# Routing of a mixture-of-experts stage done two batches at a time beside the stage ahead of it

## The chip, the core and the metric

The kernel runs on one core of one Trainium2 chip. TensorE (PE) does the matrix products, VectorE (DVE) and ScalarE (ACT) the elementwise work, GpSimd (POOL) small elementwise work and the DMAs with computed row numbers, SyncE (SP) only issues DMAs. All of them run at once and meet at semaphores. The metric is device microseconds of one execution, median of the runs.

## What is computed

`x` is 8 batches x 256 tokens x 256 features. The first layer is a gated feed-forward with one shared and one chosen expert per batch, whose two outputs are mixed by a small gate (`_L0_cond_ref`), and then a mixture of 8 experts, two for each token:

```python
x = x + _L0_ffn_ref(_L0_cond_ref(x, ...), ...)
x = x + _L1_ffn_ref(_L1_cond_ref(x, ...), ...)
...
xn = _layernorm(x, ln_gamma, ln_beta)
logits = jnp.clip(xf @ router_w.T, -CLAMP, CLAMP)
probs = e / (jnp.sum(e, axis=-1, keepdims=True) + ROUTER_EPS)
topk_p, topk_i = jax.lax.top_k(probs, TOP_K)
for eid in range(N_EXPERTS):
    gu = xe @ gate_up_w[eid].T
    hidden = jax.nn.silu(gate) * up
    out = out + hidden @ down_w[eid].T
```

The second layer is an adapter of 256-64-256 with a layernorm (`_L1_cond_ref`) and a feed-forward on quantised values with a hidden size of 1024 (`_L1_ffn_ref`).

## The kernel before

**Stage one** (lines 261 to 790) runs the gated feed-forward. Batch `i` has 8 steps `p`, two hidden chunks of 128 each: steps 0 to 3 are the shared expert, 4 to 7 the chosen one. PE does `up(i, p)` (24 matmuls, L635 to L637), then `down(i, p - 2)` (12 matmuls, L658 to L661). ACT makes the gelu (L462) and the high half of the hidden values (L479), DVE the product `hid` (L570) and the low half (L578). Between these, ACT and DVE split the weights that arrive into two 16-bit halves (L475 and L587, nine pieces per batch, `PIECES`). `up` of a step waits for the `hid` of two steps ahead. What follows stage one is spread over the next batches (`SLOTS_OF_LAST`, `SLOTS_BEFORE`, `GATE_OF_LAST`, `GATE_BEFORE`): the mixing gate (slots 1 to 4, L505 to L528, with a power on POOL, L413), layernorm (slots 5 and 6, L532 to L541, with POOL's L417 to L427) and router logits (slots 7 and 8, PE's L682 and L689).

**Routing** (L795 to L930) is a block of its own between two barriers and works on all 2048 tokens at once: softmax, the two best experts, a running count per expert as matmuls with `upper_h` and `ones_h` (L888 to L893), and then a table that says for each of the 39 blocks of 128 slots which token lies in each slot (`blk_vals`, `onehot_slot`, 32 fp32 products at L900). PE fills its waits with dummy products (`keep_warm`, L163).

**The blocks** (from L1003 on): block `j` holds up to 128 tokens of one expert. POOL gathers the rows by an indirect DMA (L1011), PE turns them (L1160), ACT and DVE split them (L1040, L1099), PE does gate and up (12 matmuls, L1173 to L1175), ACT the silu (L1045), DVE the product (L1114), PE turns it (L1183), ACT and DVE split it (L1050, L1121), PE does the down product of the block ahead (12 matmuls, L1196 to L1198), DVE moves it out (L1107), and POOL scatters it (L1021). Buffers `xg` and `orow` are three deep (`UNR`). SP loads meanwhile what the second layer needs (L1072 to L1088).

Then follow the adapter (`adapt_*`; the sums of the two expert rows at L1309 to L1314 and L1259) and the quantised feed-forward (`ffn1_*`).

## Time and profile before

| what | us |
|---|---|
| median of three runs | 613.83 |
| lowest and highest | 613.04, 615.27 |
| the profiled execution | 618.09 |
| its span | 616.1 |

PE is busy for 577.1 us of the span, DVE 428.1, ACT 290.8, POOL 170.1. A row of a timeline gives start, length, engine, line, operation, what it writes and reads, and in brackets how long the engine had been idle and what ended that. A busy PE is not PE at its peak: dummy products count as busy, too.

### The profile page before, as it was taken

To read this page: it belongs to the slowest core of one execution; us is meant where nothing else is said; L and a number is where in the kernel's file an instruction comes from. 1 tells how busy PE (TensorE), PEld (TensorE's weight loads), DVE (VectorE), ACT (ScalarE), POOL (GpSimd) and SP (SyncE) were. 2 spreads that over 40 slices of the span, in tenths; PEclk is the share of its full clock that TensorE was granted. 3 is DMA by queue.
4 is the path that set the end of the run, shared out by engine and by line. 5 is a ranking of instruction groups with operands and counts; after the bars stand their busy time and mean duration, and the time that the engine had idled before them with its cause. 6 is when DMAs were issued, how large, how long until landed. Compare 5 with 4: busy or idle time off the path is not lost. (4 is left out here: it accounts for less than half of the span.)

```text
span 616.1 us, 13088 instructions
## 1 busy us (share of the span) xinstructions
PE 577.1 (94%) x4237; PEld 428.1 (69%) x4240; DVE 428.1 (69%) x757; ACT 290.8 (47%) x434; POOL 170.1 (28%) x255
## 2 busy tenths in 40 slices
PE   7899999999999999997887998999999999897994
PEld 4788888888888888884473665666666665463363
DVE  2969998888888888886582543444445763588982
ACT  4866665655464645652101332333333333397753
POOL 1000121212130201214003453555455542552004
PEclk9999999999999999997879998999999999799977
DMA  8894344453626454421002338111111111700004
GB/s 265 297 323 158 117 159 159 159 194 113 209 103 221 136 180 178 136 102 35 33 1 56 77 100 301 59 52 60 60 60 54 56 61 59 240 2 0 1 1 137
DMA packets 51852, 72.60 MB, mean 118 GB/s; under 512 B 9140, under 2 KB 42292, under 8 KB 51828
## 3 DMA queue, kind: packets, MB, share of 16 engines
q1 hardware_dynamic: 48084, 62.05, 30.7%
q0 software_dynamic: 3744, 10.23, 5.1%
q8 instruction: 15, 0.25, 0.2%
q14 instruction: 9, 0.07, 0.0%
HBM read 60.86 MB, written 11.40 MB: 117 GB/s over the span
## 5 line engine op out<-in xcount | busy, mean ns | idle before, releaser
L635 PE MATMUL psum_half<-xt_area,ffn_area 128*128 (+1 forms) x512 | 139.7, 273 | 1.9 <-DVE ffn_area L498 1.4
L636 PE MATMUL psum_half<-xt_area,ffn_area 128*128 (+1 forms) x512 | 139.7, 273 | 0.0
L637 PE MATMUL psum_half<-xt_area,ffn_area 128*128 (+1 forms) x512 | 139.6, 273 | 0.0
L462 ACT ACTIVATE gelu_g<-psum_half 128x512 f32<-128x512 f32 x64 | 38.1, 596 | 88.2 <-PE psum_half L637 88.1
L658 PE MATMUL psum_half<-ffn_area,hid_hl 128*128 128x256 f16 x256 | 69.8, 273 | 1.2 <-DVE hid_hl L578 1.1
L660 PE MATMUL psum_half<-ffn_area,hid_hl 128*128 128x256 f16 x256 | 69.8, 273 | 0.0
L661 PE MATMUL psum_half<-ffn_area,hid_hl 128*128 128x256 f16 x256 | 69.8, 273 | 0.0
L587 DVE SCALAR_TENSOR_TENSOR ffn_area<-stage,ffn_area 128x1024 f16<-128x1024 f32 x46 | 62.5, 1374 | 3.9 <-ACT ffn_area L475 3.0
L1114 DVE SCALAR_TENSOR_TENSOR hid<-psum_half,xb_sb,gelu_g 128x512 f32<-128x512 f32 x39 | 29.3, 751 | 48.0 <-PE psum_half L1175 48.0
L1173 PE MATMUL psum_half<-moe_area,S_out 128*128 x156 | 59.2, 380 | 1.0 <-DVE S_out L1099 1.0
L1021 POOL DMA_INDIRECT moe_rows<-ffn_area,xb_sb x39 | 39.8, 1020 | 70.9 <-DVE ffn_area L1107 61.8
L1174 PE MATMUL psum_half<-moe_area,S_out 128*128 x156 | 59.2, 379 | 0.0
L1175 PE MATMUL psum_half<-moe_area,S_out 128*128 x156 | 59.2, 379 | 0.0
L570 DVE SCALAR_TENSOR_TENSOR hid<-psum_half,gelu_g 128x512 f32<-128x512 f32 x64 | 44.1, 689 | 19.3 <-ACT gelu_g L462 18.1
L635 PEld LDWEIGHTS psum_half<-xt_area,ffn_area 128*128 128x128 f16 x512 | 50.5, 99 | 8.3 <-DVE ffn_area L498 1.7
L636 PEld LDWEIGHTS psum_half<-xt_area,ffn_area 128*128 128x128 f16 x512 | 50.0, 98 | 5.9
L637 PEld LDWEIGHTS psum_half<-xt_area,ffn_area 128*128 128x128 f16 x512 | 50.0, 98 | 5.9
L163 PE MATMUL psum_half<-ones_h 128*128 128x512 bf16 x174 | 47.9, 436 | 6.4 <-POOL ones_h L407 4.1
L479 ACT ACTIVATE hid_hl<-hid 128x512 f16<-128x512 f32 x64 | 40.0, 624 | 21.0 <-DVE hid L570 21.0
L1050 ACT ACTIVATE hid_hl<-psum_half 128x512 f16<-128x512 f32 x39 | 23.3, 597 | 55.0 <-PE psum_half L1183 55.0
L578 DVE TENSOR_TENSOR hid_hl<-hid,hid_hl 128x512 f16<-128x512 f32 x64 | 43.9, 685 | 6.3 <-ACT hid_hl L479 6.3
L475 ACT ACTIVATE ffn_area<-stage 128x1024 f16<-128x1024 f32 x46 | 47.3, 1048 | 0.0
(234 smaller groups left out, 1119.5 us busy)
## 6 DMA issues: line engine op xcount, KB each, us to landing
stage<-in_Wi SPq DMA_DIRECT2D x16, 1024.0 KB, 4.9
stage<-in_guT SPq DMA_DIRECT2D x8, 1024.0 KB, 5.0
stage<-in_Wo SPq DMA_DIRECT2D x7, 1024.0 KB, 6.4
ffn_area<-moe_rows SPq DMA_DIRECT2D x16, 256.0 KB, 3.7
xt_area<-in_dnT SPq DMA_DIRECT2D x6, 512.0 KB, 7.2
xb_sb<-in_x SPq DMA_DIRECT2D x8, 256.0 KB, 2.7
residual_rows<-xb_sb SPq DMA_DIRECT2D x8, 256.0 KB, 7.1
xn_rows<-XN SPq DMA_DIRECT2D x8, 256.0 KB, 7.3
```

The lines of the kernel that those rows point to most:

```text
L163: nc.tensor.matmul(bank.rearrange("p (a b) -> p a b", a=4), ones_h[:, :], moving, start=True, stop=True)
L475: nc.scalar.activation(hi, src, ACT.Copy, scale=scale).then_inc(conv_hi, 1)
L587: nc.vector.scalar_tensor_tensor(flat3(lo), src, scale, flat3(hi), ALU.mult, ALU.subtract).then_inc(conv_lo, 1)
L635: nc.tensor.matmul(o, wh[:, k, f], XTh[:, k, tok], start=(k == 0), stop=False)
L636: nc.tensor.matmul(o, wh[:, k, f], XTl[:, k, tok], start=False, stop=False)
L637: last = nc.tensor.matmul(o, wl[:, k, f], XTh[:, k, tok], start=False, stop=(k == KD - 1))
L658: nc.tensor.matmul(pD[:, t, 0:D], hh, woh[:, f, :], start=(p % PAIRS == 0 and c == 0), stop=False)
L660: nc.tensor.matmul(pD[:, t, 0:D], hh, wol[:, f, :], start=False, stop=False)
L661: last = nc.tensor.matmul(pD[:, t, 0:D], hl, woh[:, f, :], start=False, stop=(p % PAIRS == PAIRS - 1 and c == 1))
L1173: nc.tensor.matmul(bank[:, :], xgT[:, 0, k, :], wh, start=(k == 0), stop=False)
L1174: nc.tensor.matmul(bank[:, :], xgT[:, 1, k, :], wh, start=False, stop=False)
L1175: last = nc.tensor.matmul(bank[:, :], xgT[:, 0, k, :], wl, start=False, stop=(k == KD - 1))
```

## The change

Routing as a block of its own goes. After each pair of batches (four tiles of 128 tokens, `GT`) the same steps are done for these 512 tokens, on arrays of 128 x 32 in place of 128 x 128. Each expert has a list of fixed length in DRAM (`place_dram`, 16 bytes a slot: two gates, target row, token), prefilled with padding. POOL scatters the entries of a pair there with eight indirect DMAs. DVE works out from the counts which expert and which piece of a list each block takes, in three phases: blocks 0 to 8 after four batches, 9 to 16 after six, 17 to 38 after eight. SP then loads one list piece per block (`load_entry`). A piece that is not full by then is not taken in that phase.

```diff
+    PHASES = [(0, 9, 4), (9, 17, 6), (17, NBLK, NB)]
...
+        def load_entry(sp, i, u):
...
+            row = sp.value_load(src_i[0:1, bass.ds(j, 1)], min_val=0, max_val=NROW - P)
+            if not (isinstance(i, int) and i == 0):
+                sp.wait_ge(tab_in[u], i * 16)
+            sp.dma_start(tab[:, bass.ds(j * 4, 4)], place_dram[bass.ds(row, P), :]).then_inc(tab_in[u], 16)
+
+        def load_table(sp, phase):
+
+            first, end, batches = PHASES[phase]
+            sp.wait_ge(table_ready, phase + 1)
+            sp.wait_ge(routed, 16 * TOPK * TB * batches)
+            loop = -(-first // UNR) if end == NBLK else end
+            for j in range(first, min(end, loop * UNR)):
+                load_entry(sp, j // UNR, j % UNR)
+            if end == NBLK:
+                with sp.Fori(loop, NBLK // UNR) as i:
+                    for u in range(UNR):
+                        load_entry(sp, i, u)
+
...
+        PLACE_IN = {5: 0, 7: 1}
...
+        def place_rows(pool, n):
+
+            pool.wait_ge(pads_stored, 16)
+            pool.wait_ge(placed, n + 1)
+            nc.gpsimd.tensor_tensor(vals_i[:, :, 2:4], vals_i[:, :, 2:4],
+                                    batch_rows[:, 0:1].unsqueeze(2).to_broadcast([P, GA, 2]), ALU.add).then_inc(pool_route, 1)
+            pool.wait_ge(pool_route, n + 1)
+
+        def scatter_places(some):
+            for a in some:
+                nc.gpsimd.indirect_dma_start(place_dram, bass.IndirectOffsetOnAxis(
+                    ap=pos_i[:, a:a + 1], axis=0), vals[:, a, :], None).then_inc(routed, 16)
...
+            def iteration(i):
+                g = i - 1
+                lk = linker(pool, pool_link, g * POOL_LINKS)
+                if i in PLACE_IN:
+                    place_rows(pool, PLACE_IN[i])
+                    scatter_places(range(0, 5))
+                gate_power(pool, g)
+                if i in PLACE_IN:
+                    scatter_places(range(5, GA))
+                add_residual(pool, g)
+                if i > 1:
+                    route_power(pool, g - 1)
+                if i == NB - 1:
+                    pool.wait_ge(xn_stored, 16 * PHASES[0][2])
+                    pool.wait_ge(up_done, (NB - 1) * NP + PAIRS)
+                    for u in range(UNR):
+                        gather(u)
+                norm_root(pool, g, lk)
+                norm_affine(pool, g, lk)
...
+                    if p == 3 and not first and not (isinstance(i, int) and i == 1):
+                        turned_out(act, i - 2)
+                    if p == 7 and not first:
+                        normalise(act, i - 1)
...
+            ROUTE_STEPS = {4: {1: [("probs", 0)], 5: [("first", 0)], 7: [("second", 0)]}, 5: {0: [("place", 0)]},
+                           6: {1: [("probs", 1)], 3: [("first", 1)], 5: [("second", 1)]}, 7: {0: [("place", 1)]}}
+            TABLE_STEPS = {6: {7: ["read", "counts"]}, 7: {1: ["blocks"]}}
...
+            GATE_BEFORE = {2: "transpose", 4: "logits"}
+            COUNTING = {5: {0: [("prefix", 0)]}, 6: {7: [("count", 0)]}, 7: {0: [("prefix", 1)]}}
...
+            for j in range(SHOWN):
+                if j + UNR + 1 < SHOWN + UNR:
+                    gather_shown(j + UNR + 1)
+                if j == 2:
+                    gate_power(pool, g)
+                if j == 3:
+                    place_rows(pool, 2)
+                    scatter_places(range(0, 5))
+                    pool.wait_ge(bn_done, NB)
+                    lk(nc.gpsimd.tensor_tensor(vpe, mv[:, :, 1], eps2, ALU.add))
+                    nc.gpsimd.tensor_tensor(rstd, vpe, mhalf, ALU.pow).then_inc(rstd_done, 1)
+                    scatter_places(range(5, GA))
+                if j == 6:
+                    route_power(pool, g - 1)
+                if j == 8:
+                    route_power(pool, g)
+                if j == 11:
+                    place_rows(pool, 3)
+                    scatter_places(range(0, GA))
+                if j:
+                    scatter_shown(j - 1)
...
+            def between(j):
+                if j == 0:
+                    route_dve(dve, "probs", 2, rl)
+                    route_dve(dve, "first", 2, rl)
+                if j == 1:
+                    gate_dve(dve, held, 1, g, gl)
+                if j == 2:
+                    gate_dve(dve, held, 2, g, gl)
+                    route_dve(dve, "second", 2, rl)
+                if j == 3:
+                    route_dve(dve, "place", 2, rl)
+                    gate_dve(dve, held, 3, g, gl)
+                    gate_dve(dve, held, 4, g, gl)
+                if j == 4:
+                    gate_dve(dve, held, 5, g, gl)
+                    logits_dve(dve, g - 1, rl)
+                    table_dve(dve, "read", 1, tl)
+                if j == 5:
+                    add_last_residual()
+                    table_dve(dve, "counts", 1, tl)
+                if j == 6:
+                    finish_rows()
+                if j == 7:
+                    table_dve(dve, "blocks", 1, tl)
+                if j == 8:
+                    logits_dve(dve, g, rl)
+                if j == 9:
+                    route_dve(dve, "probs", 3, rl)
+                    route_dve(dve, "first", 3, rl)
+                if j == 10:
+                    route_dve(dve, "second", 3, rl)
+                if j == 11:
+                    route_dve(dve, "place", 3, rl)
+                if j == 12:
+                    table_dve(dve, "read", 2, tl)
+                    table_dve(dve, "counts", 2, tl)
+                if j == 13:
+                    table_dve(dve, "blocks", 2, tl)
...
+        STEPS_IN = {0: [("columns", NB - 1), ("transpose", NB - 2)], 1: [("logits", NB - 2)], 2: [("hidden", NB - 1)],
+                    3: [("count", 1), ("prefix", 2)], 7: [("transpose", NB - 1)], 8: [("logits", NB - 1)],
+                    11: [("count", 2), ("prefix", 3)]}
...
+            def first_rows():
+                pe.wait_ge(gelu_done, NB * NP)
+                transpose_x(0, 0)
+            cond_pe(pe, held, first_rows)
+            pe.wait_ge(table_ready, 1)
             pe.reg_load(expert[0], be_i[0:1, 0:1])
...
+            for j in range(SHOWN):
+                if j + 1 in (PHASES[1][0], PHASES[2][0]):
+                    pe.wait_ge(table_ready, 2 if j + 1 == PHASES[1][0] else 3)
+                if j == 1:
+                    pe.wait_ge(ev_done, 2 * NB)
+                block(j // UNR, j % UNR, first=(j == 0), between=STEPS_IN.get(j, []))
```

New helpers: `gate_power`, `add_residual`, `norm_root`, `norm_affine` are POOL's steps of before, each a function; `route_power` is the exponential of the logits as a power on POOL. `normalise` and `turned_out` do on ACT what DVE's slots 6 and 7 did. `route_dve` holds the steps "probs" (5 operations), "first" (6), "second" (8) and "place" (6), `table_dve` the steps "read" (1), "counts" (8 in phase 0, 11 in phase 1, 8 in phase 2) and "blocks" (8); `gate_pe` has the counts on PE as "prefix" (5 small matmuls) and "count" (1). In blocks 0 to 17 (`SHOWN`) the moving out of the down product is on ACT (`emit`), and the gather of block `j + 4` is issued ahead of the scatter of block `j - 1`.

SP's order from the last batch on is: table of phase 0, rows of batch 6, residual of batch 7, table of phase 1, rows of batch 7, weights of the second layer (`w1_in`, `w2_in`), table of phase 2, residual rows, adapter weights. Stage one's loops over batches are written out on PE, DVE and POOL. In the adapter, the expert rows of batches 0 and 1 are added by DVE as each lands (`rank_in`); there are two dummy products at its first step, and the bias products at the end of the feed-forward's first half stand, but for two banks, ahead of the maximum:

```diff
+                if b == 0:
+                    keep_warm(pe, pL[1], 2)
...
-            keep_warm(pe, pL[1], 14)
+            keep_warm(pe, pL[1], 6)
+            pe.wait_ge(g_done, gelu_ready(FC - 1, 2))
+            for n in range(2):
+                add_bias(halves[1][:, n, :])
+            pe.wait_ge(g_done, gelu_ready(FC - 1, 3))
+            add_bias(halves[1][:, 2, :])
+            keep_warm(pe, pL[1], 4)
             pe.wait_ge(g_done, gelu_ready(FC - 1, 4))
             max_everywhere(pe, hmax, pR, ht_rdy, hd_dn)
             add_bias(halves[0][:, 3, :])
-            for n in range(3):
-                add_bias(halves[1][:, n, :])
```

On PE at the end of stage one there stood the last down product, the gate's columns (`E_out`), the turning of rows (`XN`) and the logits, then dummy products and a barrier:

```order
L658 MATMUL psum_half<-ffn_area,hid_hl 128x256
L660 MATMUL psum_half<-ffn_area,hid_hl 128x256
L661 MATMUL psum_half<-ffn_area,hid_hl 128x256
L670 MATMUL psum_half<-ident,E_out 128x1 [waits ev_done]
L670 MATMUL psum_half<-ident,E_out 128x1
L670 MATMUL psum_half<-ident,S_out 128x1 x2
L682 MATMUL psum_half<-ident,XN 128x128 [waits xn_ready]
L682 MATMUL psum_half<-ident,XN 128x128 x3
L674 MATMUL psum_half<-row,ones 128x256 [waits gprod_done]
L689 MATMUL psum_half<-rw_sb,xnT 128x8 [waits xnTc_done]
L689 MATMUL psum_half<-rw_sb,xnT 128x8 x3
L161 UNCONDITIONAL_BRANCH
```

Now the rows of block 0 are turned (L1362) ahead of the last down product (L939 on), and the products of block 0 (L1375) follow at once:

```order
L942 MATMUL psum_half<-ffn_area,hid_hl 128x256
L1362 MATMUL psum_half<-ident,ffn_area 128x128 [waits xg_in0,gelu_done]
L1362 MATMUL psum_half<-ident,ffn_area 128x128
L939 MATMUL psum_half<-ffn_area,hid_hl 128x256 [waits hl_done]
L941 MATMUL psum_half<-ffn_area,hid_hl 128x256
L942 MATMUL psum_half<-ffn_area,hid_hl 128x256
...
L942 MATMUL psum_half<-ffn_area,hid_hl 128x256
L1422 TENSOR_LOAD book [waits table_ready]
L1375 ISA [waits conv_lo,h_done,xl_done]
L1375 MATMUL psum_half<-moe_area,ffn_area 128x512
L1376 MATMUL psum_half<-moe_area,ffn_area 128x512
```

Columns, turning and logits have moved behind L1375. On DVE, the first step of the loop over batches had the product, two weight pieces and the low half, and then the next step:

```order
L570 SCALAR_TENSOR_TENSOR hid<-psum_half,gelu_g 128x512 [waits hl_done,gelu_done]
L586 ISA
L587 SCALAR_TENSOR_TENSOR ffn_area<-stage,ffn_area 128x2x512 [waits conv_hi]
L586 REGISTER_ALU
L587 SCALAR_TENSOR_TENSOR ffn_area<-stage,ffn_area 128x2x512 [waits conv_hi]
L578 TENSOR_TENSOR hid_hl<-hid,hid_hl 128x512 [waits hh_done]
L567 REGISTER_ALU
L570 SCALAR_TENSOR_TENSOR hid<-psum_half,gelu_g 128x512 [waits hl_done,gelu_done]
L586 REGISTER_ALU
```

In the last batch, "place" of the second pair now stands there, and "blocks" begins one step later:

```order
L802 SCALAR_TENSOR_TENSOR hid<-psum_half,gelu_g 128x512 [waits hl_done,gelu_done,table_link]
L820 SCALAR_TENSOR_TENSOR ffn_area<-stage,ffn_area 128x2x512 [waits conv_hi] x2
L810 TENSOR_TENSOR hid_hl<-hid,hid_hl 128x512 [waits hh_done]
L716 TENSOR_TENSOR stats<-psum_half,mv_all 128x32 [waits routed,prefix_done]
L718 TENSOR_TENSOR book<-stats 128x64 [waits route_link]
L719 TENSOR_REDUCE book<-book 128x8 [waits route_link]
L720 CAST book<-book 128x8 [waits route_link]
L721 TENSOR_SCALAR book<-book 128x8 [waits route_link]
L722 TENSOR_SCALAR book<-book 128x8 [waits route_link]
L802 SCALAR_TENSOR_TENSOR hid<-psum_half,gelu_g 128x512 [waits hl_done,gelu_done]
...
L774 TENSOR_TENSOR moe_area<-spread,mv_all 1x72
L775 TENSOR_TENSOR spread<-spread 1x8 [waits table_link]
```

Six operations have come between two `hid` products here, and eight between the next two. On POOL, around the first blocks, gathers (L1011) and scatters (L1021) alternated, each behind a copy of its row numbers:

```order
L1009 COPY xb_sb<-xb_sb 128x1 [waits xt_done]
L1011 DMA ffn_area<-xn_rows,xb_sb 128x256 [waits mix_link]
L1018 COPY xb_sb<-xb_sb 128x1
L1021 DMA moe_rows<-ffn_area,xb_sb 9088x256 [waits out_ready,mix_link]
L1009 COPY xb_sb<-xb_sb 128x1 [waits xt_done]
L1011 DMA ffn_area<-xn_rows,xb_sb 128x256 [waits mix_link]
```

Now the blocks' own DMAs share the queue with routing:

```order
L1093 DMA ffn_area<-xn_rows,book 128x256 [waits tab_in1,xt_done]
L493 TENSOR_TENSOR book<-book,tiny 128x8x2 [waits placed,pads_stored]
L499 DMA placed_rows<-book 18304x4 [waits pool_route]
L499 DMA placed_rows<-book 18304x4 x4
L1131 TENSOR_TENSOR tiny<-tiny 128x2 [waits bn_done]
L1132 TENSOR_TENSOR tiny<-tiny 128x2 [waits pool_link]
L499 DMA placed_rows<-book 18304x4 x3
L1098 DMA moe_rows<-ffn_area,book 22400x256 [waits out_ready]
L1093 DMA ffn_area<-xn_rows,book 128x256 [waits tab_in2,xt_done]
L1098 DMA moe_rows<-ffn_area,book 22400x256 [waits out_ready]
L1093 DMA ffn_area<-xn_rows,book 128x256 [waits xn_stored,tab_in0,xt_done]
L1098 DMA moe_rows<-ffn_area,book 22400x256 [waits out_ready]
```

The three L1093 are the gathers of blocks 7, 8 and 9. In front of the one of block 8 there now stand the third pair's eight scatters (L499), a wait for the statistics of batch 7 (`bn_done`) and the scatter of block 2.

## Rows read from the trace of the kernel before

**Rows 1.** Busy time by stretch: PE, PEld, DVE, ACT, POOL, clock, DMA share, GB/s.

```profile
250.52:280.50 29.98, 28.88 (x261) 25.27 (x260) 25.78 (x47) 15.84 (x23) 2.86 (x4) 1.00 0.37 122
280.50:331.50 51.00, 40.77 (x223) 25.03 (x220) 31.43 (x89) 4.26 (x7) 9.68 (x16) 0.83 0.10 29
331.50:513.60 182.10, 178.35 (x1157) 117.75 (x1158) 91.89 (x164) 64.04 (x115) 87.78 (x146) 0.99 0.27 83
```

**Rows 2.** Timeline of PE from the last down product to the first block.

```profile
280.17 0.28 PE L658 MATMUL psum_half<-ffn_area,hid_hl 128*128 128x256 f16 x1 [1.10 <-DVE hid_hl L578]
...
313.25 10.45 PE L900 MATMUL psum_half<-ffn_area,xt_area 128*128 128x117 f32 x64 [2.81 <-DVE xt_area L863]
...
331.53 0.39 PE L1173 MATMUL psum_half<-moe_area,S_out 128*128 x1 [1.02 <-DVE S_out L1099]
```

**Rows 3.** Timeline of PE: turning of a block's rows, five blocks on end.

```profile
365.63 0.38 PE L1160 MATMUL psum_half<-ident,ffn_area 128*128 128x128 f32 x2
...
370.18 0.38 PE L1160 MATMUL psum_half<-ident,ffn_area 128*128 128x128 f32 x2
...
377.92 0.69 PE L1160 MATMUL psum_half<-ident,ffn_area 128*128 128x128 f32 x2 [3.02 <-DMA ffn_area<-xn_rows,xb_sb]
...
384.06 0.38 PE L1160 MATMUL psum_half<-ident,ffn_area 128*128 128x128 f32 x2
```

**Rows 4.** Chain of work that ended last: start, length, what; two gathers.

```profile
326.84 3.19 DMA ffn_area<-xn_rows,xb_sb
...
370.68 7.20 DMA ffn_area<-xn_rows,xb_sb
```

**Rows 5.** Timeline of ACT: gelus of steps 2, 3 and 7 of the last batch; a table load.

```profile
259.26 0.60 ACT L462 ACTIVATE gelu_g<-psum_half 128x512 f32<-128x512 f32 x1 [2.31 <-PE psum_half L637]
...
264.69 0.60 ACT L462 ACTIVATE gelu_g<-psum_half 128x512 f32<-128x512 f32 x1 [2.52 <-PE psum_half L637]
...
276.49 0.60 ACT L462 ACTIVATE gelu_g<-psum_half 128x512 f32<-128x512 f32 x1 [1.87 <-PE psum_half L637]
...
282.36 1.28 ACT L490 ACT_TABLE_LOAD   x1
```

**Rows 6.** Timeline of DVE: one product of stage one, slot 7, two operations of routing.

```profile
252.31 0.69 DVE L570 SCALAR_TENSOR_TENSOR hid<-psum_half,gelu_g 128x512 f32<-128x512 f32 x1
...
260.23 0.68 DVE L552 COPY xnT<-psum_half 128x512 f32<-128x512 f32 x1
...
303.38 0.29 DVE L832 TENSOR_REDUCE stage<-stage 128x16 f32<-128x128 f32 x1
...
310.22 0.18 DVE L850 CAST stage<-stage 128x32 f32<-128x32 int32 x1
```

**Rows 7.** POOL: gathers (groups by line), scatters' time to landing (line L1021), two moments.

```profile
L1011 POOL DMA_INDIRECT ffn_area<-xn_rows,xb_sb x39 | 38.8, 995 | 28.4 <-POOL xb_sb L1009 28.4
...
DMA to landing us min/median/max: 2.4/2.4/7.2
...
248.36 2.16 POOL L427 TENSOR_TENSOR XN<-XN,bet 128x512 f32<-128x512 f32 x1
...
282.18 1.26 POOL L427 TENSOR_TENSOR XN<-XN,bet 128x512 f32<-128x512 f32 x1
```

**Rows 8.** Busy time by stretch, columns as in rows 1, around the late gather.

```profile
375.00:380.00 5.00, 2.08 (x10) 1.60 (x11) 1.18 (x2) 0.38 (x1) 1.19 (x2) 0.77 0.93 309
```

**Rows 9.** SP's queue: the end of one adapter load and the next's beginning.

```profile
335.51 0.34 SPq L1077 DMA_DIRECT2D ffn_area<-in_cbetaT  x1
337.01 0.40 SPq L1072 DMA_DIRECT2D ffn_area<-in_cW  x1
```

**Rows 10.** DMA issues: KB each and median us to landing.

```profile
out<-moe_area SPq DMA_DIRECT2D x8, 256.0 KB, 2.2
...
tiny<-in_b1T SPq DMA_DIRECT2D x1, 4.0 KB, 7.3
```

**Rows 11.** Timeline: sum of expert rows of batch 1; dummy products ahead of the maximum.

```profile
526.93 1.26 POOL L1259 TENSOR_TENSOR ffn_area<-ffn_area 128x512 f32<-128x512 f32 x1 [7.33 <-DMA ffn_area<-moe_rows]
...
581.85 4.88 PE L163 MATMUL psum_half<-ones_h 128*128 128x512 bf16 x14
```

1385 lines of the change are left out of this document (727 added, 658 removed).

## The prediction

> **What bounds the kernel now.** I read the busy times by stretch first. PE works without a gap in stage one and in the blocks; between the two lie 51.0 us [rows 1] in which its busy 40.8 us are dummy products for the most part. The timeline of PE gives the exact ends: the last down product begins at 280.17 and the first product of block 0 stands at 331.53 [rows 2]. That gap is a chain of short steps: gate and layernorm of the last batch, routing with some 60 dependent DVE operations, the table's 10.45 us on PE [rows 2], and a first gather of 3.19 us [rows 4]. Of what lies in it only the last batch's own steps need the last batch. Then I read the blocks: rows are turned at 365.63 and 370.18, so a block takes 4.55 us, and PE sets that. Once a gather came late: 377.92 where 374.73 was due, and the next one at 384.06, 6.14 us on in place of 4.55 [rows 3]. The wait cost 3.19 us and the lower clock behind it 1.59, in all 4.8. The granted clock averaged 0.77 there [rows 8], so part of that stretch ran at 1.2 GHz in place of 2.4; the gather had taken 7.20 us, while SP's 4 MB for the second layer filled the DMA engines (share 0.93) [rows 4, 8]. DVE is at 25.78 of 29.98 us in the last batch, and at half in the blocks [rows 1]; these two numbers say how much room the moved work has.
>
> **Start of block 0: the gain.** Products of block 0 now need the last `h`, the last weight piece and the split rows of block 0. PE's last gelu starts at 276.49 [rows 5]. Stage one gains on PE two "prefix" and a "count", about 0.7 us (11 matmuls of at most 32 columns, priced at a twentieth of a microsecond each). The first "prefix" also waits for "second" of DVE: step 7 of batch 4 has 2.3 us of ordinary DVE work and eight more operations. An operation on 128 columns takes 0.29 and one on 32 takes 0.18 [rows 6], with the gap between them 0.21, so 1.7 us. DVE ends some 0.6 us behind PE's down product: 0.6 us of wait.
> DVE's lag over all steps: the ordinary work of a step is 2.3 us (product and low half 0.6 each, a piece 1.14) against a step of 3.93 us ((276.49 - 264.69) / 3 [rows 5]), and the steps 0, 2, 3 and 4 carry more. Slots 6 and 7 leave DVE (0.73 and 0.68 [rows 6]). Followed step by step, the lag of `hid` behind its gelu grows to some 3.5 us in the first steps of batches 5 and 7, where "place", "counts" and "blocks" come together (1.3, 1.9 and 1.7 us). `up` waits for the `hid` of two steps ahead, so PE stands only from a lag of about 3.9 us: cover there, but with 0.4 us to spare. I take 0 and keep 0 to 3 us. At the end of stage one a lag of 1.4 us is left.
> So the last gelu starts at 277.8. Then ACT's high half (281.2), DVE's low half and last piece, ACT's `normalise` (two of 0.55), the table load of 1.28 [rows 5], ACT's and DVE's split of block 0's rows (0.4 each): products of block 0 start at 284.6. Rows of block 0 are there by then: scatters of the second pair end at 270 behind `gate_power`, the table entries come from 274.6, three gathers are issued up to 278. **Gain 331.5 - 284.6 = 46.9 us** (49 to 43).
>
> **Steps put into the blocks: PE.** Columns, hidden, two turnings and two logits: a step with hidden and logits took 5.43 us (264.69 - 259.26 [rows 5]), 1.50 over a plain one; columns and turning are 0.44 each. That makes 0.44 + 2 x 0.44 + 1.50 + 1.06 = 3.9, with prefix and count 4.5 us. About 0.5 of it falls where block 1 waits for its pipeline to fill. **Loss 4.0 us.**
> **DVE.** It is busy 91.89 us in 39 blocks [rows 1], 2.4 each, of which some 0.4 (a 128x256 move) is ACT's now: 4.55 - 2.0 = 2.6 us are free. The steps take 2.3, 2.3, 3.0, 3.0, 2.1, 3.0, 2.2 and 1.7 us in blocks 0 to 7 (operations at 0.21, the gate's and layernorm's wide ones at what stands in stage one) and less afterwards, 2.4 at most. Blocks 2, 3 and 5 are over by 0.4 us; blocks 4 and 6 give it back, and the low half of a block is wanted only after the next block's products. No loss if all fits, and 6 us if each of the 14 blocks is late by 0.4.
> **POOL.** A gather is 1.0 us on the queue (995 ns [rows 7]) and I take the same for the 16-byte scatters. Behind the scatters of the third pair and the wait for `bn_done` in block 4 are queued the scatters of blocks 2 on and the gather of block 8. It lands some 1.8 us ahead of need. Scatters of the fourth pair leave 2 us to the gather of block 16. Nothing lost, with little to spare.
>
> **The second phase: a new wait.** Entries 9 to 16 hang on "blocks" in block 7. Counted from the end of block 7's gate-and-up products: `hid` (0.9), split (1.0, it waits for ACT) and eight operations (1.7) end at 3.6 us. Then SP reads the row number and issues (337.01 - 335.85 = 1.2 us for the like, with a loop's end [rows 9]). The landing I take as 2.2, the shortest, and 7.3 the longest that the rows show [rows 10]: it is 2 KB on a queue with nothing ahead. The gather takes 3.2 [rows 4]. Rows of block 9 are there at 10.2, and PE wants them at 6.1 (4.55 + 0.44 + 1.06 for turning and logits). PE stands 4.1 us, and as in rows 3 the clock behind that costs half as much again: 1.9. **Loss 6.0 us** (0 if it is met by slippage before, 11 at the longer landing). Phase three has four blocks for the same chain and hides it; it costs 4 us where the table is late by 5.
> **The late gather of before.** The 4 MB are now cut in two: weights while blocks 9 on run, whose gathers are issued three blocks ahead, and 2 MB of residual rows when gathers are one block ahead again. I take a third of 4.8, so **gain 3.3 us** (0 to 4.8).
> **Second layer.** Batch 1's rows no longer pass POOL's 1.26 us [rows 11]: gain 1.3, less 0.3 for two dummy products. The bias products before the maximum replace four of the 14 dummy ones (4.88 us [rows 11]) and delay the maximum as much as they shorten what follows: 0 (from -2 to +1). **Gain 1.0 us.**
>
> Sum: -46.9 + 4.0 + 6.0 - 3.3 - 1.0 = **-41.2 us**. The span of 616.1 becomes 574.9, the profiled 618.1 becomes 576.9, and the median of 613.8, which is 4.3 us below that execution, 572.6.
>
> **A rule against the change.** Beside two-input DVE work POOL's operation took 2.16 us where it takes 1.26 alone [rows 7]; but POOL's gathers in the blocks took 995 ns in the mean, with DVE half busy [rows 1, 7]. The Trainium skill (SBUF — State Buffer, on the "DVE blocks DMA" trap) says that descriptors of a POOL-issued DMA cannot be written while VectorE runs an operation in a two-port mode. The first row agrees with such a lock. By that rule the 32 new scatters, which stand beside DVE's small SBUF-to-SBUF copies and scalings, would queue up: 585.6 by that rule (the first rival), 572.6 by the 995 ns.
>
> **Rivals.**
> *Scatters held up by DVE.* If each of the eight took 1.9 us (the gather's 1.0 and the 0.9 by which POOL's operation grew [rows 7]), the queue would be 7.2 us later at two places that have 1.8 and 2 us: 5.4 + 5.2, with the clock 13 us: **585.6**. For it: rows 7's pair. Against: 39 gathers with hardly a spread. Chance 0.07.
> *DVE becomes the bound.* Stage one stands 3 us and blocks 0 to 13 are late by 0.5 each, 10 us: **582.6**. For it: 86% busy already [rows 1], and cover of 0.4 us. Against: most new operations are of 0.2 us. Chance 0.2.
> *The second phase's wait is hidden* because PE itself slipped before it, or its landing is shorter: 6.0 us less, **566.6**. Chance 0.2.
> *Table loads land late*, at 7.3 us: 5.1 more at block 9, **577.7**. Chance 0.08.
> *Slower than before.* An entry waits for the landing of the third one before it, so 22 entries of the last phase come at a third of landing + 1.2 us. It decides from 12.5 us (a block's 4.55 x 3, less 1.2); to lose the 41.2 us on 22 blocks, entries must be 6.4 us apart, a landing of 18 us. More than that gives **over 614**. The longest in the rows is 7.3 [rows 10]. Chance 0.01.
> The forecast has the other 0.44. That the change doesn't do what it says is part of the second rival: the steps are there, but beside nothing.
>
> **How the numbers follow.** Likeliest 572.6. The fast side reaches to the hidden wait and an earlier start (565), the slow side to DVE as the bound (584); beyond lie some 0.15. A measurement of this kernel can tell 0.5%, about 3 us, from no change. Faster 0.98, same 0.01, slower 0.01.
>
> **What would show it.** Block 0's first product 46 to 48 us earlier; blocks of 4.55 us with 0.4 to 1.5 more where `STEPS_IN` names a step; a gap of PE of 3 to 5 us before the turning of block 9's rows, ended by a gather, and none before block 17; no wait of `up` for `hid` in batches 5 and 7. I am wrong if PE waits for DVE in stage one, if scatters of 16 bytes take well over 1 us of POOL, or if the gap at block 9 is missing or twice as long.

## The result, and the profile after

| | before | changed |
|---|---|---|
| median, lowest and highest of four runs | 613.43 (611.88 to 615.27) | 594.76 (593.06 to 598.88) |
| ratio, 95% interval | | 0.9703 (0.9664 to 0.9742) |
| profiled execution, its span | 618.09, 616.1 | 598.88, 597.1 |
| last gelu of stage one starts | 276.49 | 284.66 |
| block 0's first product | 331.53 | 293.48 |
| from there to block 38's first product | 178.00 | 194.66 |
| from there to the end | 106.57 | 108.96 |

The change gains 18.7 us, 3%. The forecast was 572.6, with 565 to 584 as its range: 22 us too fast, and outside. Both profiled executions are slower than the others of their kernel, at the same mean granted clock of 0.964, so they are compared with each other. In the trace the gain of 41.2 us became 19.0: 8.9 us were lost up to block 0, 10.0 in the blocks, 3.4 behind them.

The page of the changed kernel, busy times and the slices (each 14.9 us):

```profile
span 597.1 us, 12477 instructions
PE 549.8 (92%) x4082; PEld 408.5 (68%) x4083; DVE 425.2 (71%) x831; ACT 304.4 (51%) x470; POOL 225.9 (38%) x279
...
PE   7899999999998999989699779998999998988991
...
DVE  2979988887989889998378545544446662988693
```

PE's gap between stage one and the blocks is gone [rows 1, 2]. What stands in its place are dents: at slice 17 (253 to 268), at 19 (283 to 298) and at 22 and 23 (328 to 358). DVE stands at 9, 9 and 8 in the slices 16 to 18 around the first of them. PE's waits up to block 0 and in the first twelve blocks (us in total, times, longest):

```profile
PE psum_half L939 <- ACT E_out L565: 5.6, 6, 2.7
PE psum_half L884 <- DVE book L711: 1.2, 1, 1.2
...
PE psum_half L1375 <- DVE ffn_area L1238: 4.9, 2, 4.3
PE psum_half L1398 <- DVE hid_hl L1262: 3.2, 2, 2.9
PE psum_half L1362 <- DMA ffn_area<-xn_rows,book: 2.9, 2, 2.1
PE psum_half L1375 <- DVE book L781: 1.1, 1, 1.1
```

**Stage one, batch 7.** The largest of the six waits, on DVE, ACT and PE in turn, and the busy times around it (PE, PEld, DVE, ACT, POOL, then PE's granted clock):

```profile
252.69 1.13 DVE L766 TENSOR_SCALAR spread<-spread 1x8 f32<-1x8 f32 x1
...
254.65 2.72 DVE L820 SCALAR_TENSOR_TENSOR ffn_area<-stage,ffn_area 128x1024 f16<-128x1024 f32 x2
257.30 0.68 DVE L810 TENSOR_TENSOR hid_hl<-hid,hid_hl 128x512 f16<-128x512 f32 x1
...
259.12 0.69 DVE L802 SCALAR_TENSOR_TENSOR hid<-psum_half,gelu_g 128x512 f32<-128x512 f32 x1
259.85 0.63 ACT L619 ACTIVATE hid_hl<-hid 128x512 f16<-128x512 f32 x1 [3.02 <-DVE hid L802]
260.38 0.58 ACT L565 ACTIVATE E_out<-psum_half 128x512 f32<-128x512 f32 x1
261.11 0.35 PE L939 MATMUL psum_half<-ffn_area,hid_hl 128*128 128x256 f16 x1 [2.71 <-ACT E_out L565]
...
256.00:260.00 4.00, 2.40 (x22) 1.89 (x20) 3.83 (x11) 0.98 (x2) 0.21 (x1) 1.00 0.24 68
260.00:264.00 4.00, 2.90 (x15) 1.92 (x15) 3.76 (x12) 2.49 (x5) 3.33 (x3) 0.64 0.96 296
```

The gelu of slot 1 had started at 255.30, `hid` came 3.8 us later, since DVE was still at slot 0 with two pieces and six operations of "place". The move of `E_out` stands behind `hid`'s high half in ACT's queue, and PE's `down` of slot 0 needs that move. PE was ready for that `down` at 258.40 (261.11 less its wait of 2.71), and the move ended 2.0 us after `hid` began; so `hid` could have started 1.1 us after its gelu's start without a wait, and started 3.8 us after. PE stood, and the granted clock was 0.64 in the next 4 us.

**Ahead of block 0**, on POOL, ACT and PE:

```profile
281.30 2.93 POOL L469 TENSOR_TENSOR book<-tiny,amax 128x16 f32<-128x16 f32 x1 [2.74 <-DVE amax L678]
284.43 1.04 POOL L1093 DMA_INDIRECT ffn_area<-xn_rows,book  x1 [0.20 <-issue]
...
289.77 0.20 POOL L477 TENSOR_TENSOR tiny<-tiny 128x2 f32<-128x2 f32 x1
290.00 1.09 ACT L571 ACTIVATE XN<-XN,tiny 128x256 f32<-128x256 f32 x2 [3.28 <-POOL tiny L477]
291.11 1.28 ACT L633 ACT_TABLE_LOAD   x1
293.48 0.60 PE L1375 MATMUL psum_half<-moe_area,ffn_area 128*128 x1 [4.30 <-DVE ffn_area L1238]
290.00:296.00 6.00, 2.52 (x6) 0.87 (x7) 0.42 (x1) 3.33 (x6) 3.57 (x3) 0.66 0.25 79
```

**Blocks 7 to 11**: first the table's chain that block 9's rows hang on, then the power that DVE waits for:

```profile
336.48 0.22 DVE L781 TENSOR_SCALAR book<-rstd_all,spread 1x8 int32<-1x8 f32 x1
337.04 0.39 PE L1375 MATMUL psum_half<-moe_area,ffn_area 128*128 x1 [1.14 <-DVE book L781]
339.86 0.98 POOL L1093 DMA_INDIRECT ffn_area<-xn_rows,book  x1 [6.95 <-issue]
342.71 0.44 PE L1362 MATMUL psum_half<-ident,ffn_area 128*128 128x128 f32 x2 [2.12 <-DMA ffn_area<-xn_rows,book]
...
351.49 2.93 POOL L469 TENSOR_TENSOR book<-tiny,amax 128x16 f32<-128x16 f32 x1
354.45 0.19 DVE L699 TENSOR_REDUCE book<-book 128x4 f32<-128x32 f32 x1 [4.06 <-POOL book L469]
357.85 0.39 PE L1398 MATMUL psum_half<-moe_area,hid_hl 128*128 x1 [2.90 <-DVE hid_hl L1262]
```

By term, in the trace (block periods are the distances of each block's first product, 4.55 us in the kernel before):

| term | forecast | measured |
|---|---|---|
| last gelu | +1.3 | +8.2 |
| last gelu to block 0 | 6.8 | 8.8 |
| block 0 at 1.2 GHz (7.45 us, before 4.18) | not foreseen | +3.3 |
| PE's added steps in the blocks (2.5 in blocks 1 to 6, 1.5 in 7 and 8) | +4.0 | +4.0 |
| blocks 7 and 8 (6.30, 9.34), less their 1.5 of added steps | +6.0 | +5.0 |
| blocks 10 and 11 (10.23, 5.90) | not foreseen | +7.0 |
| late gather (block 9: 9.32 before, 4.62 now; block 22: 6.60 now) | -3.3 | -2.7 |
| tail | -1.0 | +2.4 |

### The profile page after: what moved, and what is told of

The parts are those of the page before. It is cut to its first block, busy times and chain, and to the rows that moved or that the text cites. A ratio compares the mean times of both kernels' runs of the same rounds, so it can differ in the third digit from the quotient of the medians.

```text
span 597.1 us, 12477 instructions
## 1 busy us (share of the span) xinstructions
PE 549.8 (92%) x4082; PEld 408.5 (68%) x4083; DVE 425.2 (71%) x831; ACT 304.4 (51%) x470; POOL 225.9 (38%) x279
## 4 chain that ended last, share of the span: by engine, by line
PE 54%; DVE 16%; issue 11%; POOL 9%; ACT 6%; DMA 2%; SPq 0%; POOLq 0%; ACTq 0%; DVEq 0%
PE psum_half L1375 5%; PE psum_half L1376 5%; PE psum_half L1377 5%; PE psum_half L916 4%; PE psum_half L918 4%; PE psum_half L917 4%; DVE ffn_area L820 3%; PE psum_half L1398 3%; PE psum_half L1400 3%; PE psum_half L1399 3%; PE psum_half L1385 2%; DVE moe_area L820 2%; DVE hid_hl L810 2%; DVE hid L802 2%; PE psum_half L939 2%
## 5 line engine op out<-in xcount | busy, mean ns | idle before, releaser
L916 PE MATMUL psum_half<-xt_area,ffn_area 128*128 128x256 f16 x512 | 139.5, 273 | 1.9 <-DVE ffn_area L787 1.4
L918 PE MATMUL psum_half<-xt_area,ffn_area 128*128 128x256 f16 x512 | 139.6, 273 | 0.0
L917 PE MATMUL psum_half<-xt_area,ffn_area 128*128 128x256 f16 x512 | 139.5, 273 | 0.0
L939 PE MATMUL psum_half<-ffn_area,hid_hl 128*128 128x256 f16 x256 | 70.3, 275 | 5.7 <-ACT E_out L565 5.6
L1375 PE MATMUL psum_half<-moe_area,ffn_area 128*128 x156 | 60.7, 389 | 6.0 <-DVE ffn_area L1238 4.9
L820 DVE SCALAR_TENSOR_TENSOR ffn_area<-stage,ffn_area 128x1024 f16<-128x1024 f32 x46 | 60.8, 1338 | 3.0 <-ACT ffn_area L615 2.3
L1376 PE MATMUL psum_half<-moe_area,ffn_area 128*128 x156 | 60.7, 389 | 0.0
L1377 PE MATMUL psum_half<-moe_area,ffn_area 128*128 x156 | 60.5, 388 | 0.0
L1253 DVE SCALAR_TENSOR_TENSOR hid<-psum_half,book,gelu_g 128x512 f32<-128x512 f32 x39 | 29.3, 750 | 42.5 <-PE psum_half L1377 42.5
L459 POOL TENSOR_TENSOR tiny<-tiny 128x2 f32<-128x2 f32 x8 | 5.7, 714 | 124.3 <-DVE tiny L652 124.3
L1398 PE MATMUL psum_half<-moe_area,hid_hl 128*128 x156 | 43.7, 280 | 4.8 <-DVE hid_hl L1262 4.7
L1400 PE MATMUL psum_half<-moe_area,hid_hl 128*128 x156 | 43.7, 280 | 0.0
```

Of the source, the lines that this page charges most:

```text
L820: nc.vector.scalar_tensor_tensor(flat3(lo), src, scale, flat3(hi), ALU.mult, ALU.subtract).then_inc(conv_lo, 1)
L916: nc.tensor.matmul(o, wh[:, k, f], XTh[:, k, tok], start=(k == 0), stop=False)
L917: nc.tensor.matmul(o, wh[:, k, f], XTl[:, k, tok], start=False, stop=False)
L918: last = nc.tensor.matmul(o, wl[:, k, f], XTh[:, k, tok], start=False, stop=(k == KD - 1))
L939: nc.tensor.matmul(pD[:, t, 0:D], hh, woh[:, f, :], start=(p % PAIRS == 0 and c == 0), stop=False)
L1375: nc.tensor.matmul(bank[:, :], xgT[:, 0, k, :], wh, start=(k == 0), stop=False)
```

## The experiments

All times in us. "Last gelu" and "block 0" are starts, "blocks" runs from block 0's to block 38's first product, "tail" from there to the end of the span.

| run | median | ratio to before (interval) | last gelu | block 0 | blocks | tail |
|---|---|---|---|---|---|---|
| before, 2nd trace (e16) | 613.73 | one run | 275.80 | 330.07 | 178.2 | 103.4 |
| changed | 594.76 | 0.970 (0.966 to 0.974) | 284.66 | 293.48 | 194.7 | 109.0 |
| e1 | 595.61 | 0.969 (0.963 to 0.974) | 285.47 | 295.29 | 196.0 | 104.0 |
| e2 | 591.34 | 0.964 (0.959 to 0.968) | 284.19 | 293.00 | 187.0 | 105.4 |
| e3 | 595.40 | 0.969 (0.963 to 0.974) | 285.76 | 294.57 | 193.8 | 105.5 |
| e4 | 594.51 | 0.969 (0.964 to 0.973) | 285.14 | 293.96 | 191.4 | 106.2 |
| e5 | 590.81 | 0.962 (0.957 to 0.968) | 283.36 | 292.17 | 187.1 | 109.3 |
| e6 | 593.59 | 0.965 (0.959 to 0.971) | 284.64 | 289.03 | 194.9 | 108.6 |
| e7 | 598.84 | 0.976 (0.970 to 0.982) | 283.24 | 294.10 | 193.0 | 109.0 |
| e8 | 579.87 | 0.943 (0.935 to 0.950) | 282.49 | 289.10 | 183.4 | 108.8 |
| e9 | 590.39 | 0.964 (0.958 to 0.970) | 280.62 | 289.44 | 195.0 | 105.2 |
| e10 | 589.95 | 0.964 (0.958 to 0.971) | 282.79 | 287.19 | 193.8 | 104.8 |
| e11 | 592.98 | 0.969 (0.964 to 0.975) | 282.53 | 291.34 | 192.6 | 105.7 |
| e12 | 577.39 | 0.942 (0.938 to 0.946) | 284.07 | 288.47 | 180.9 | 104.4 |
| e13 | 594.23 | 0.967 (0.962 to 0.973) | 285.38 | 294.20 | 192.6 | 105.0 |
| e14 | 592.96 | 0.963 (0.954 to 0.972) | 281.16 | 289.98 | 194.5 | 108.5 |
| e15 | 575.75 | 0.938 (0.932 to 0.945) | 279.71 | 284.12 | 185.3 | 104.4 |
| e17 | 578.08 | 0.936 (0.929 to 0.943) | 279.39 | 283.79 | 182.8 | 109.3 |
| e18 | 589.06 | 0.955 (0.948 to 0.962) | 277.74 | 286.56 | 192.3 | 108.4 |

The tails fall in two groups, near 105 (103.4 to 106.2) and near 109 (108.4 to 109.3). It seems to turn on the execution: the four runs of one kernel fall apart by as much, e8's into 576.7, 577.4 and 582.4, 583.2, e10's into 587.6, 587.8 and 592.1, 593.6, and the profiled one lies where its tail puts it. But only one run of each has a trace. A median of four can therefore lie in either group or between them. So the stages are compared in the traces, and a difference of medians under 4 us shows little by itself.

### Stage one: ScalarE's queue, or VectorE's load (e1, e7, e9, e11, e14, e18)

**e1**: in `cond_act`, `move_out` of E_out and S_out from slots 2 and 6, ahead of the gelu, to slots 1 and 5, ahead of the high half.

> The changed kernel, with ScalarE's move of E_out and S_out (L565) put one step earlier: after the pieces of slots 1 and 5, ahead of the high half of the hidden values, where it stood behind it and ahead of the next gelu. In the changed kernel PE waited 5.6 us in six places for that move; the last gelu of stage one started at 284.66 (before: 276.49). Theory 1 (ScalarE's own queue carries VectorE's lag to PE: the move stands behind a high half that waits for the late hid): the six waits go, and with them the half clock of 260.9 to 264.5, so the last gelu starts at 276.9 to 279 and the kernel gains 5 to 8 us (587 to 590). Rival (VectorE itself is the bound in batches 5 and 7): PE meets the same lag at the next wait, for hid or its low half; the last gelu stays after 282 and the kernel gains under 2.5 us.

All six waits for `E_out` went, and the last gelu did not move. PE met the lag at the next place, the gate's columns, and again at a lower clock:

```profile
267.84 0.48 PE L863 MATMUL psum_half<-row,ones 128*128 128x256 f32 x1 [3.00 <-DVE row L641]
256.00:262.00 6.00, 6.00 (x57) 5.26 (x55) 5.79 (x14) 3.46 (x6) 1.97 (x2) 1.00 0.49 139
262.00:268.00 6.00, 3.00 (x28) 2.46 (x26) 5.65 (x16) 2.14 (x4) 4.78 (x5) 1.00 0.70 216
268.00:274.00 6.00, 6.00 (x39) 4.65 (x40) 3.79 (x10) 2.25 (x4) 2.12 (x4) 0.72 0.66 219
```

The third number behind the stretch's length is DVE: 5.79 and 5.65 of 6. My theory fell, the rival holds: ACT's queue says where the lag of DVE is felt.

**e7** moved steps without removing any:

```diff
-5: {0: [("place", 0)]}      TABLE_STEPS = {..., 7: {1: ["blocks"]}}
+5: {1: [("place", 0)]}      TABLE_STEPS = {..., 7: {5: ["blocks"]}}
-COUNTING = {5: {0: [("prefix", 0)]}
+COUNTING = {5: {1: [("prefix", 0)]}
```

> The changed kernel, with three routing steps at other slots of stage one and none removed: "prefix" and "place" of the first pair in slot 1 of batch 5 in place of slot 0, and "blocks" of the first phase in slot 5 of batch 7 in place of slot 1. Theory (VectorE has room on the whole but its steps stand in a cluster of batch 6's slot 7 to batch 7's slot 2, where it is busy without a gap from 244 to 268): with the cluster broken the lag stays under 2 us, PE's 1.2 us for the mask and most of the 2.7 us with its half clock go, and the last gelu starts at 278.5 to 281 in place of 284.66; 4 to 6 us gained (589 to 591). Rival (VectorE is full over the whole of batches 5 to 7): the wait comes back at a later slot, the last gelu stays after 283, under 2 us gained.

The last gelu came at 283.24, the wait of 2.7 us for `E_out` stayed, and with "blocks" so late block 0's rows came late, too (PE waited 1.9 us for them, and block 0 started 0.6 later). The rival holds for these moves. The median is 4.1 us above the changed kernel's, which the trace, 1.0 us shorter than the changed kernel's, doesn't explain; all four runs are at 597.9 or more.

**e9** takes work from DVE alone (half the columns of these pieces are left as they were, so the output isn't the reference's):

```diff
+if i >= 4 and p < 3:
+    w = o3.shape[-1] // 2
+    o3, src, h3 = o3[:, :, 0:w], src[:, :, 0:w], h3[:, :, 0:w]
```

> The changed kernel with less work on VectorE in batches 4 to 7: the low half of the weight pieces of slots 0 to 2 (four a batch, L820, 1.22 us each) is made for half their columns only, so the other half keeps older values and the output isn't the reference's. That takes 4 x 0.6 = 2.4 us a batch from VectorE and nothing from another engine. In the changed kernel the last gelus of batches 1 to 7 stood at 73.24, 108.22, 142.43, 176.63, 212.28, 246.52 and 284.66; beside the 33.83 us of the kernel before, batch 5 took 1.82 more, batch 7 4.31 more and the other four 0.38 to 1.15. Theory (VectorE's own queue is the bound of batches 5 and 7): batch 5 takes under 34.5 us and batch 7 under 35.2, the last gelu starts at 279.5 to 281, 3.5 to 5 us gained (589.5 to 591.5). Rival (a chain of latencies between the engines, in which VectorE's amount of work counts for little): batch 7 stays over 37 us, under 1.5 us gained.

Batch 7 took 35.52 us in place of 38.14, batch 5 35.13 in place of 35.65, and the median fell by 4.4. So DVE's load carries most of batch 7's loss (2.6 of 4.3 us), though both batches ended a little above the forecast.

**e11** moves `normalise` behind the next batch's first gelu:

```diff
-if p == 7 and not first: normalise(act, i - 1)
+if p == 0 and not first and not (isinstance(i, int) and i == 1): normalise(act, i - 2)
```

> The changed kernel, with ScalarE's normalise (L571, 1.09 us) after the gelu and the pieces of the next batch's slot 0 in place of ahead of that gelu (batch 6's stays where it was). In the changed kernel batches 2, 3, 4 and 6 took 0.38 to 1.15 us more than before, each with a wait of PE of 0.4 to 1.2 us for E_out in slot 2, and the first gelu of batch 7 came 1.9 us later against the kernel before than the gelu ahead of it. Theory (normalise delays the next batch's first gelu, and that the move of E_out): batches 2, 3, 4 and 6 take 33.8 to 33.95 us, and batch 7 loses about 1 us less: last gelu at 281 to 282.5, 2 to 3.5 us gained (591.5 to 593). Rival (the wait for E_out comes from VectorE's lag and not from ScalarE's order): the batches stay at 34.2 us, under 1 us gained.

Batches 2, 3, 4 and 6 took 33.65, 33.64, 33.81 and 33.80: the 0.4 us of each batch were ACT's order. Batch 7 gained nothing (38.86).

**e14** joins e9 and e11, **e18** takes away all but 2 of 256 columns of POOL's scaling as well. Neither computes the reference's output.

> The changed kernel with the edits of e9 and e11 at once: the low half of four weight pieces a batch for half their columns in batches 4 to 7 (output not the reference's) and normalise after the next gelu. Alone, e9 had batches 4 to 7 at 33.61, 35.13, 33.64 and 35.52 us, e11 at 33.81, 36.04, 33.80 and 38.86 (kernel before: 33.83 each). Theory (stage one's loss is these two and no third: ScalarE's normalise ahead of the next gelu in every batch, and VectorE's load in batches 5 and 7): batches 2, 3, 4 and 6 take 33.6 to 33.9, batch 5 34 to 35 (with the 0.4 to 1.2 us that PE waits for the mask), batch 7 33.8 to 35; the last gelu starts at 277.3 to 279.5 in place of 284.66 (before: 276.49), 5 to 7 us gained (588 to 590). Rival (a third cause in batch 7, as the columns' chain behind "place" and "blocks"): batch 7 stays over 36, the last gelu after 280.5.

> e14 (less VectorE work in batches 4 to 7, normalise after the next gelu), and GpSimd scales only 2 of 256 columns by gamma and beta (L483, L484) for batches 4 to 6, so that these two operations take 0.2 to 0.7 us in place of 1.26 to 1.6 each; the output isn't the reference's for that as well. In e14 batch 7 still took 37.87 us: beside these two VectorE's two half pieces took 2.36 in place of 1.34 and its low half 1.75 in place of 0.69, PE then waited 2.4 us for E_out at 1.2 GHz behind it. Theory (the third cause in batch 7 is the two engines holding each other up): the pieces take 1.34 and the low half 0.69, batch 7 takes 33.9 to 35.5 and the last gelu starts at 277 to 279. Rival (the cluster of "counts", "place" and "blocks" is the cause, and the collision only moves it): batch 7 stays over 36.5.

In e14 batch 7 still took 37.87 and the median was 592.96 (588 to 590 forecast), so the rival of a third cause held; in e18 it took 34.19 and the last gelu stood at 277.74, in the forecast range. What the third cause is shows in the same DVE operations, first of e14, then of e18, which differ only in POOL's scaling:

```profile
250.44 2.36 DVE L826 SCALAR_TENSOR_TENSOR ffn_area<-stage,ffn_area 128x512 f16<-128x512 f32 x2
252.72 1.75 DVE L812 TENSOR_TENSOR hid_hl<-hid,hid_hl 128x512 f16<-128x512 f32 x1
250.76 1.49 POOL L483 TENSOR_TENSOR XN<-XN,gam 128x512 f32<-128x512 f32 x1 [2.70 <-ACT XN L571]
252.33 1.59 POOL L484 TENSOR_TENSOR XN<-XN,bet 128x512 f32<-128x512 f32 x1
...
250.70 1.28 DVE L827 SCALAR_TENSOR_TENSOR ffn_area<-stage,ffn_area 128x512 f16<-128x512 f32 x2
251.91 0.68 DVE L813 TENSOR_TENSOR hid_hl<-hid,hid_hl 128x512 f16<-128x512 f32 x1
```

The low half takes 0.68 alone and 1.75 beside POOL's scaling, two half pieces 2.36 in place of 1.28, and the scaling itself 1.5 and 1.6 in place of 1.26. `hid` of slot 1 came 2.2 us after its gelu's start in e18 and 4.4 in e14. What the stage lost beyond the forecast is thus three things: ACT's order, DVE's load, and the two engines holding each other up. With all three taken away, the last gelu stands at the forecast 277.8. Their parts don't add up one by one, since batch 7 took 35.52 in e9, 38.86 in e11 and 37.87 in e14.

The third isn't new. In batch 7 of the kernel before two pieces took as long beside the scaling (2.43 alone), and its batches took 33.83 all the same; in the changed kernel it made the 1x8 operation shown above 1.13 and two pieces 2.72. It costs PE something where DVE is behind already:

```profile
248.16 3.44 DVE L587 SCALAR_TENSOR_TENSOR ffn_area<-stage,ffn_area 128x1024 f16<-128x1024 f32 x2 [0.25 <-ACT ffn_area L475]
```

### Ahead of block 0 (e4, e6, e10)

**e4** puts `keep_warm(pe, pL[1], 18)` behind the wait for `h_done`.

> The changed kernel, with 18 dummy products on PE between stage one's last down product and block 0, in the 4.3 us in which PE waits for block 0's split rows. Nothing else is moved. In the changed kernel block 0's products ran 0.43 us apart in place of 0.22, and block 1 followed block 0 by 7.45 us (before: 4.18). Theory (the idle 4.3 us costs the clock of block 0): block 1 follows at 4.2 to 4.8 us, 2.7 to 3.2 us gained (591.5 to 592). Rival (the clock falls after stage one whatever PE does there, or the dummies end late): under 1 us gained.

Block 1 followed block 0 by 4.92 in place of 7.45, and the granted clock was 1.00 from 290 to 299 (the changed kernel: 0.65 from 293.4 to 301). 2.5 us in the trace, just under the forecast; the median moved by 0.3, which neither bears the gain out nor denies it. For the trace the theory holds: the gap costs its own length and then the clock of block 0.

**e6** calls `first_split()` in ACT's last slot ahead of `normalise`; **e10** adds POOL's three gathers ahead of `route_power`.

> The changed kernel, with ScalarE's split of block 0's rows (L1157) ahead of its normalise of batch 6 (L571) in the last slot of stage one, where it stood behind normalise and the table load. In the changed kernel PE's last down product ended near 289.1 and block 0's products began at 293.48: normalise waited until 290.0 for GpSimd's roots (L474 to L477), which stand behind three gathers in GpSimd's queue. Theory (that queue is the last thing late ahead of block 0): block 0's products start 5.2 to 6.5 us after the last gelu in place of 8.8, the clock of block 0 stays high and block 1 follows at 4.2 to 5.5 us in place of 7.45; 4 to 6 us gained in all (589 to 591). Rival (the weights' last piece on VectorE and the silu table take its place): under 2 us gained.

> The kernel with ScalarE's split of block 0's rows ahead of normalise (e6), and with GpSimd's three gathers of blocks 0 to 2 ahead of its power of batch 5 in its queue, where they stood behind it (281.3 to 284.2, then gathers to 288.3, then the roots to 290.0). In e6 block 0 began 4.4 us after the last gelu, but block 1 followed at 6.68 and block 2 at 6.84 us: ScalarE's normalise and table load, and so block 0's silu, still waited for the roots. Theory (GpSimd's queue is what is late behind block 0 too): the roots end near 287.5, the wait for E_out goes, blocks 1 and 2 follow at 4.3 to 5.2 and 5.4, 2.5 to 4 us less than e6 (589.5 to 591). Rival (the low clock of these blocks comes from elsewhere and silu isn't what they wait for): blocks 0 and 1 stay over 12.5 us together, under 1 us gained on e6.

In e6 block 0 came 4.4 us behind the last gelu in place of 8.8. But blocks 0 and 1 took 6.68 and 6.84, and of the 4 to 6 us forecast 1.2 arrived in the median, as few as its rival said (under 2). In e10 they took 6.75 and 6.82. The gathers, now first, waited for their list pieces until 281.45, and the power and the roots behind them were no sooner: normalise could start 5.3 and 5.4 us after the last gelu. From e10:

```profile
291.44 0.25 PE L861 MATMUL psum_half<-ident,E_out 1*128 1x1 f32 x2 [1.49 <-ACT E_out L565]
293.94 0.60 PE L1376 MATMUL psum_half<-moe_area,ffn_area 128*128 x1 [0.56 <-DVE ffn_area L1239]
```

PE waits in block 0 for `E_out`, which stands behind ACT's normalise and table load, and block 1 then runs at half clock (its products take 0.60). The forecast for e10 fell, as it took the roots for 2.5 us earlier; that the median of 589.95 lies in the forecast range is luck, since blocks 0 and 1 gained nothing, the last gelu came 1.9 us sooner and the tail was of the other group. In e12, where normalise starts 3.1 us after the last gelu, that wait is absent and the two blocks take 4.92 and 5.41. So the mechanism stands, and e10 didn't pull it.

### In the blocks (e2, e5)

**e2** calls the two `route_power` ahead of `gather_shown(j + 4)`, the first one at j = 5; **e5** has "blocks" ahead of `finish_rows`:

```diff
-if j == 6: route_power(pool, g - 1)
+if j == 5: route_power(pool, g - 1)
...
-if j == 7: table_dve(dve, "blocks", 1, tl)
+if j == 6: table_dve(dve, "blocks", 1, tl)
```

> The changed kernel, with GpSimd's two router powers (L469, 2.93 us each) of batches 6 and 7 moved ahead of the gathers of blocks 9 and 12 in its queue; they stood behind the gathers of blocks 10 and 12. In the changed kernel VectorE waited 2.46 and 4.06 us for them, PE 0.76 and 2.90 us in block 10, and blocks 10 and 11 took 10.23 and 5.9 us. Theory (the powers are what is late): both VectorE waits go, blocks 10 and 11 take 5.0 to 5.6 and 4.6, 5 to 7 us less in all (588 to 590). Rival (the loads of SP, 0.96 to 1.06 DMA share from 347 to 357 us, hold the gathers of these blocks up): the VectorE waits go but PE waits 2 to 3.5 us for rows at block 11, and under 3 us are gained.

Blocks 10 and 11 took 4.55 and 4.75, 6.8 less, so the 7.0 us are POOL's two powers. The median fell by 3.4 only and missed the forecast (588 to 590): one run was at 587.2, the one in the trace, and four at 590.1 to 592.5. The DMA share beside them was as high as in the changed kernel (1.06), so the rival falls (busy PE, PEld, DVE, ACT, POOL, clock, DMA share, GB/s of e2):

```profile
352.00:357.00 5.00, 5.00 (x34) 3.25 (x33) 4.18 (x14) 2.32 (x5) 3.78 (x5) 1.00 1.06 350
```

> The changed kernel, with VectorE's step "blocks" of the second phase done in block 6, ahead of finish_rows, where it stood in block 7. It was ready at 336.70 there, the first list piece was issued at 337.46 and PE stood 1.14 us for the table and 2.12 us for block 9's rows; blocks 7 and 8 took 6.30 and 9.34 us. The scatters of the third pair were issued by 328.6, so the list pieces could be read from 331 on. Theory (the chain behind "blocks" is what block 9 waits for): block 6 is 0.5 to 1.5 us longer, block 8 takes 5.5 to 6 us and block 7 4.6 to 5.2, 3.5 to 5.5 us less in all. Since GpSimd's power of batch 6 still stands behind the gather of block 10, it comes earlier as well and the wait in block 10 may shrink by up to 3 us more: 587 to 591. Rival (the scatters' landing or SP is late too): block 8 stays over 8 us and under 2 us are gained.

Block 8 took 5.40 in place of 9.34 and block 7 5.87 in place of 6.30, 4.4 less, with block 6 at 4.79; block 10 fell to 9.20. The chain behind "blocks" was block 9's wait, as forecast, and the median of 590.81 is in the range.

### The tail (e3, e13, e16, and e17's last block)

The turning is PE's product that brings the maximum to all partitions (L1770).

**e3** gives the bias products and dummies their old order; **e13** adds `if n == 0: pool.wait_ge(rh_done, 2 * FC)` ahead of POOL's additions.

> The changed kernel, with the bias products and dummy products of the last feed-forward in the order of the kernel before (14 dummies, then the maximum's turning, then all bias products). In the changed kernel the maximum's turning (L1770) starts 4.8 us after the maximum is ready on VectorE (before: 1.8), and the end comes 31.9 us after it (before: 29.5). Theory (nine one-row products at 1.2 GHz stand ahead of the turning): the turning starts 1.5 to 2.3 us after the maximum, and three rescalings that took 5.12 us beside GpSimd's additions take 2.1 again as the additions start later: 3 to 6 us gained (589 to 592). Rival (the clock falls at that place anyway, and what is taken from ahead of the turning is paid behind it): under 1.5 us gained.

> The changed kernel, with GpSimd's additions of the last feed-forward (L1678) starting only after VectorE's 16th and last rescaling (L1747). In the traces so far those additions began beside VectorE's last three rescalings, which then took 3.1 to 5.1 us in place of 2.07, and the end came 30.6 to 32.0 us after the maximum's turning (one trace of the kernel before: 29.5, where the additions began behind them). The order of the bias products had no part in it (e3: 31.6). Theory (the two engines hold each other up, and VectorE is what the last products wait for): the three rescalings take 2.1 us, the end comes 29 to 30.2 us after the turning, 1.5 to 2.5 us gained (592 to 593.5). Rival (GpSimd's five additions, 6.5 to 7.5 us, are themselves last if they begin later): the end stays at 31 or more, nothing gained.

> The kernel before, unchanged, for a second trace of it. Theory: stage one, the blocks and the time from the maximum's turning to the end vary little from execution to execution, and the late gather (block 9 took 9.32 us in place of 4.55) stands in every one, of another size; the stretch from the last feed-forward's first product to the turning is either near 24 or near 27 us by the clock, as in the traces of the changed kernel. 612 to 616. Rival: the tail of the kernel before has 29.5 us only by chance, and another execution shows 30.5 or more.

e3 gained nothing in the median, and the end came 31.6 us behind the turning: its theory fell. From the last feed-forward's first product to that turning the changed kernel took 27.34 in its trace, e5, e6, e7, e8, e14, e17 and e18 26.5 to 27.7, e4 25.3, and e1, e2, e9 to e13 and e15 23.7, with the same code in that stretch; the kernel before had 24.11 and, in e16, 22.47, which is outside both of the values forecast for it. The rest of e16's theory holds: the time from the turning to the end was 29.5 again, and a late gather stood there again (blocks 8 and 9 took 5.12 and 8.99). In the long ones the clock falls 20 us into the stretch, 7 us ahead of the turning, where in e15 it falls at the turning (changed kernel, then e15, both from 15 us on):

```profile
553.00:563.00 10.00, 9.60 (x33) 3.24 (x32) 7.40 (x7) 4.75 (x5) 0.00 (x0) 0.76 0.00 1
...
534.50:544.50 10.00, 9.38 (x41) 3.62 (x41) 8.05 (x11) 4.51 (x5) 0.00 (x0) 0.98 0.00 1
```

Why it does so in some executions stays open. In e13 the rescalings took 2.08 where they had taken 5.12 beside POOL's additions, and the end came 31.1 us behind the turning. The changed kernel had 31.9, but e12, without e13's edit, 30.7, so nothing is gained that stands out and the rival (31 or more) holds:

```profile
578.21 5.12 DVE L1747 TENSOR_SCALAR moe_area<-moe_area,spread 128x1024 f32<-128x1024 f32 x3
577.99 6.47 POOL L1678 TENSOR_TENSOR moe_area<-moe_area,stage 128x512 f32<-128x512 f32 x4 [43.87 <-ACT moe_area L1703]
...
573.41 2.08 DVE L1749 TENSOR_SCALAR moe_area<-moe_area,spread 128x1024 f32<-128x1024 f32 x3
```

What is the same in every trace of the changed kernel and its relatives is the time behind the last operation. SyncE's eight stores (first issue, time to the last one's issue), and then the last thing on POOL's queue, a DRAIN with which the program's last block ends (length in ns, start), of the kernel before and of the changed one:

```profile
602.52 7.78 SPq L1443 DMA_DIRECT2D out<-moe_area  x8
L1608 POOLq DRAIN  x1: 7767/7767/7767, 608.1 to 608.1; - x1
...
579.46 9.29 SPq L1660 DMA_DIRECT2D out<-moe_area  x8
L1829 POOLq DRAIN  x1: 10377/10377/10377, 586.5 to 586.5; - x1
```

From the last store's issue to the span's end are 5.8 us in the kernel before (both traces) and 8.4 in the changed one (7.8 to 8.8 in its relatives). The stores don't decide it: SyncE was through with its wait for them at 590.97, and the span ended at 597.11, 0.2 us behind POOL's drain. That drain ended 6.5 us behind POOL's last addition in both traces of the kernel before and 9.1 us in each of the 18 of the changed kernel and its relatives, whatever the clock or the tail was. POOL had issued 78 DMAs in the kernel before (39 gathers and 39 scatters) and 110 in the others, the 32 of routing among them. That is 0.083 us for each DMA in both, by division; no run changes their number alone, so the cause is argued from these two kernels. It fits that e17's block of its own for SyncE's wait left the 8.8 as they were: POOL's drain was as long. (The text of e17 counts from the landing by its median; by the last store's own landing it is 3.7 us in the kernel before and 5.3 to 6.3 in the changed one, e1 to e15 and e18.)

### Together (e8, e12, e15, e17)

> The changed kernel with five edits at once: ScalarE's moves one step earlier (e1), GpSimd's powers ahead of the gathers (e2), "blocks" in block 6 (e5), the split of block 0's rows ahead of normalise (e6), and the three steps at other slots (e7). Theory (the waits are independent, each with its own place): the gains of the profile add up, 6.8 (e2) + 4 to 5 (e5) + 4 to 6 (e6) + 4 to 7 (e7 with e1): 572 to 577. Rival (what is taken away in one place comes back in the next, as VectorE's load is the bound in blocks 0 to 13): 580 to 586.

> The changed kernel with the edits that take a wait away, at once: ScalarE's moves one step earlier (e1), GpSimd's powers ahead of the gathers of blocks 9 and 12 (e2), "blocks" in block 6 (e5), the split of block 0's rows ahead of normalise (e6), GpSimd's gathers of blocks 0 to 2 ahead of its power (e10) and normalise after the next gelu (e11). The moves of e7, which made batch 5 longer, aren't in it. Theory (the waits have a place each, and what is left is VectorE's load in batches 5 and 7): last gelu at 280 to 282, block 0 4.5 to 5 us behind it, blocks 0 to 38 in 181 to 184 us, 573 to 578 in all. Rival (waits taken away here come back on VectorE): last gelu after 283 and blocks over 185 us, 580 to 584.

> e12 with two more edits: "blocks" of the first phase in slot 3 of batch 7 in place of slot 1, and GpSimd's additions of the last feed-forward after VectorE's last rescaling (e13). In e12 batch 7 took 40.66 us (changed kernel: 38.14) with 3.3 us of PE's wait for the gate's columns behind "place" and "blocks"; in e8, with "blocks" in slot 5, it took 35.91. Theory (it is the cluster in batch 7's slots 0 to 2 that counts there): batch 7 takes 36 to 38 us, the gathers still have their entries at 278 to 280 and block 0 follows the last gelu by 4.4 us; the tail gives 1 to 2: 571 to 575. Rival (VectorE's load of the whole batch counts): batch 7 stays at 39.5 to 41, 575.5 to 577.5.

> e15 without GpSimd's later additions (e13 gained nothing by them), with two more edits. First: in the last batch of stage one GpSimd makes the roots and the scaling by gamma and beta of batch 6 (L474 to L484) ahead of the power of batch 5, which they stood behind (282.0 to 285.3 in e15); there PE waited 3.2 us for E_out in block 0, and blocks 0 and 1 took 8.43 and 6.61 us. Theory (the power in that queue is what is late once the rest is early): no wait of 2 us or more is left in block 0, blocks 0 and 1 take 4.3 to 6 and 4.6 to 5.5 us, 3.5 to 5 us less than e15: 570 to 573. Rival (VectorE then waits for the power in block 0 and holds the split of the hidden values up): under 2 us less, 573.5 to 576. Second: SyncE's last wait stands in a block of its own, behind all engines' other work. In every trace of the changed kernel and its relatives the span ended 6.4 to 6.7 us after the last store had landed, in both of the kernel before 4.1. If that is a matter of the program's last block, it shows 4 to 5 here; if not, 6.4 or more.

e8 gave 579.9, 0.1 under its rival's range (580 to 586) and over the theory's (572 to 577), between its two pairs of runs. Block 0 waited 2.4 us for rows, as "blocks" came late (e7's edit). e12 gave 577.4, in the forecast range, with blocks 0 to 38 in 180.9; but the last gelu came at 284.07 (280 to 282 forecast, after 283 by the rival). Of what e11 saves in batches 2 to 6 nothing is left there: batch 7 grew from 38.14 to 40.66. In e15 "blocks" in slot 3 brought batch 7 to 36.30, as its theory said. Yet the 4.4 us went again in block 0, which waited for a chain that hadn't moved with it, and blocks 0 and 1 took 8.43 and 6.61; the median of 575.75 is in the rival's range:

```profile
281.98 3.31 POOL L469 TENSOR_TENSOR book<-tiny,amax 128x16 f32<-128x16 f32 x1
...
290.05 0.25 PE L863 MATMUL psum_half<-ident,E_out 1*128 1x1 f32 x2 [3.16 <-ACT E_out L565]
```

e17, with roots and scaling ahead of that power, got 2.5 of them back (6.42 and 6.16); 3.5 to 5 were forecast, and the median of 578.08 lies above the ranges of theory and rival. Its trace lies in the group of long tails. e12, e15 and e17 can't be told apart by their medians, and all three beat both kernels: 5.8 to 6.4% under the kernel before, 2.8 to 3.2% under the changed one by the medians.

## Why the prediction was wrong

**DVE's lag in stage one** was followed step by step, and its size came out right: 3.5 us were forecast, 3.2 stood between gelu's end and `hid` in slot 1 of batch 7. The step that failed is the next one: "`up` waits for the `hid` of two steps ahead, so PE stands only from a lag of about 3.9 us". That is one reader of `hid`. Two others are nearer: the move of `E_out`, which stands in ACT's queue behind the high half of slot 1, and the chain of columns in slots 2 and 3 (e1). The cover there was 1.1 us in batch 7. "0 to 3 us" should have been 6.9, with `normalise` and POOL's scaling (below) in it. (The three gelus of rows 5 are those of steps 3, 4 and 7, not 2, 3 and 7; the 3.93 us taken from them are right.) As forecast `up` never waited for `hid`, and that told nothing.

**ACT's `normalise`** was costed where it ends stage one, and not in the six batches where it stands ahead of the next gelu. It cost 0.4 us a batch, 1.2 the first time (by e11, in batches 2, 3, 4 and 6).

**POOL and DVE together.** The rule I weighed was the one on descriptors, and its rows 7. The changed kernel's 32 scatters took 972 ns in the median, the longest 1.83:

```profile
L499 POOL DMA_INDIRECT placed_rows<-book x32: 954/972/1833, 189.4 to 377.6; - x32
```

So that rival was rightly a small one. But rows 7's other half, that POOL's operation took 2.16 in place of 1.26, has a mirror which I didn't look for: beside it two pieces of DVE took 3.44 in place of 2.43 in the same trace. The Trainium skill (SBUF — State Buffer, section "SBUF: two separate sides") says that a DVE operation with two SBUF inputs and a GpSimd operation that reads SBUF exclude each other, and that "the other fully blocks". By that rule a change that moves either has a price on both; the traces of e14 and e18 agree (1.75 against 0.68 us for the same low half).

**The start of block 0.** 6.8 us from the last gelu were 8.8: the roots that `normalise` waits for stood behind three gathers and a power of 2.93 us on POOL. I had listed POOL's queue in the blocks and not here. And a gap of 4.3 us costs the clock behind it, which I had charged at block 9 and not at block 0 (e4: 2.5).

**The second phase** was right in its chain: 5.0 in all where 6.0 stood, its entry landing in 1.6 where 2.2 was taken (e5 gives 4.4 back). But ahead of block 9's turning PE waited 2.1 us where 4.1 stood, and 1.1 already in block 8 for the table itself (L1375 behind DVE's L781), a wait that the prediction doesn't name. PE's steps (4.0) and the late gather (3.3 forecast, 2.7 measured) were right as well, and there is no gap ahead of block 17.

**POOL's powers** are the term that wasn't there: 7.0 us. The prediction went through POOL's queue for the scatters and gathers and left the two L469, 2.93 us each, out. They stand behind gathers that wait for the second phase's table, and DVE waits for both (e2). The rival that DVE becomes the bound (582.6, chance 0.2) had the kind right in stage one, with 3 us where 6.9 came, and not in the blocks, where DVE itself waited for POOL. None of the rivals was a sum of several.

**The tail** was put at 1.0 us gained and measured at 2.4 lost. Up to the last feed-forward's first product it was 3.2 us shorter (1.6 beside the second trace of the kernel before), so the gain was there. From there to the turning it was 3.2 longer, with the lower clock; and 2.6 are POOL's longer drain. The prediction charged the 32 scatters on POOL's queue and nothing behind it.

## What to carry to other kernels

When work moves onto an engine, its lag isn't judged by the reader that you first think of: list everyone who waits for that engine, the other engines' in-order queues among them, and take the nearest. Here DVE was near nine tenths busy, and a wait taken away elsewhere came back at the next place (e1); less work on it (e9, e18) or a step at another place (e15) moved the end of the stage most. And go through every instruction of a moved queue, since the one left out (a power of 2.93 us, twice) cost more than any term that was counted in the blocks. Last, read what an engine does behind its last operation, too.

## What was not expected of the hardware

PE came from full speed into a gap of 4.3 us, and block 0 ran behind it at a granted clock of 0.65 in the mean: 7.45 us, and 4.92 at 1.00 with dummy products in the gap. An 8-element operation on DVE took 1.13 us where it takes 0.16, beside POOL's scaling, and ended with it (253.82 and 253.79); in e9 the same pair did so again. So a small operation can lose as much as a large one. And POOL's drain at the end of the program took 2.6 us more in every trace with 110 of its DMAs than in both with 78.
